# Weight order, ring depth and the places of the weight splits in a graph layer on one TensorE

**Trace summary.** How to read it: one execution, slowest core, us unless ns; L and a number is a source line. 1 busy time by engine, 2 the same in 40 slices (tenths; PEclk the granted TensorE clock), 3 DMA queues, 4 the chain that set the end, 5 groups by cost and what they waited for, 6 DMA issues and landing times.

```text
span 138.9 us, 4252 instructions
## 1 busy us (share of the span) xinstructions
PE 123.3 (89%) x1920; PEld 104.0 (75%) x1920; DVE 73.0 (53%) x151; ACT 47.6 (34%) x82; POOL 15.8 (11%) x46
## 2 busy tenths in 40 slices
PE   6699489998299999999998996599999999959992
PEld 2299458987168997996997664379998999837881
DVE  0644492249901797171769596700123678988131
ACT  3130500081008841001999059112000708974000
POOL 7101406960000000000000000000000070000000
PEclk9999959999959999999999999999999999999999
DMA  4999999989999999999999899580897600000003
GB/s 144 406 422 416 421 418 425 420 324 324 383 415 420 416 413 387 385 314 385 389 347 326 300 432 321 217 302 17 309 333 300 281 0 5 0 0 5 0 24 90
DMA packets 6421, 39.00 MB, mean 281 GB/s; under 512 B 1210, under 2 KB 1674, under 8 KB 1796
## 3 DMA queue, kind: packets, MB, share of 16 engines
q1 hardware_dynamic: 6100, 38.49, 71.8%
q10 hardware_dynamic: 304, 0.25, 0.7%
HBM read 38.34 MB, written 0.39 MB: 279 GB/s over the span
## 4 chain that ended last, share of the span: by engine, by line
issue 61%; DMA 9%; PE 8%; POOL 6%; ACT 5%; DVE 5%; POOLq 2%; SPq 1%
DMA ring<-weights 9%; POOL hot L373 6%; ACT w_hi L393 3%; PE aux L834 2%; PE aux L836 2%; PE aux L835 2%; POOLq L63 2%; DVE w_lo L602 2%; SPq L317 1%; ACT L477 1%; ACT q L427 1%; ACT w_hi L397 1%; PE acc L836 1%; PE acc L834 1%; DVE xn L629 1%
## 5 line engine op out<-in xcount | busy, mean ns | idle before, releaser
L596 DVE TENSOR_TENSOR w_lo<-ring,w_hi 128x2048 fp32r<-128x2048 f32 x11 | 25.1, 2284 | 1.7 <-ACT w_hi L393 1.7
L771 PE MATMUL acc<-k,ring 128*64 128x96 f32 x512 | 22.3, 247 | 0.0
L771 PEld LDWEIGHTS acc<-k,ring 128*64 128x64 f32 x512 | 21.4, 137 | 1.0 <-issue 0.7
L393 ACT CAST w_hi<-ring 128x2048 fp32r<-128x2048 f32 x11 | 20.7, 1897 | 2.7 <-DMA ring<-weights 2.5
L834 PE MATMUL stat<-w_hi,h_hi 128*96 128x512 f32 x16 | 8.0, 500 | 5.5 <-DVE w_lo L596 3.3
L771 PE MATMUL acc<-xc,ring 128*64 128x96 f32 x256 | 11.4, 247 | 1.1 <-DMA ring<-weights 1.1
L771 PEld LDWEIGHTS acc<-xc,ring 128*64 128x64 f32 x256 | 10.7, 137 | 2.0 <-DMA ring<-weights 1.6
L378 POOL TENSOR_TENSOR rstd_n<-rscr_n,mhalf 96x1 f32<-96x1 f32 x1 | 2.5, 2547 | 81.9 <-DVE rscr_n L694 81.9
L771 PE MATMUL acc<-q,ring 128*64 128x96 f32 x256 | 11.4, 247 | 0.0
L771 PEld LDWEIGHTS acc<-xn,ring 128*64 128x64 f32 x256 | 10.7, 137 | 0.9 <-issue 0.9
L771 PE MATMUL acc<-xn,ring 128*64 128x96 f32 x256 | 11.2, 247 | 0.0
(11 more groups left out here) (182 smaller groups left out, 185.1 us busy)
## 6 DMA issues: line engine op xcount, KB each, us to landing
ring<-weights SPq DMA_DIRECT2D x36, 1024.0 KB, 9.0
x_sb<-xT SPq DMA_DIRECT2D x1, 240.0 KB, 3.0
out<-v2n_all SPq DMA_DIRECT2D x1, 192.0 KB, 2.1
out<-v2n_all SPq DMA_DIRECT2D x2, 96.0 KB, 1.7
x_sb<-xT ACTq DMA_DIRECT2D x1, 144.0 KB, 3.2
b_all<-b ACTq DMA_DIRECT2D x3, 32.0 KB
cols_sb<-cols SPq DMA_DIRECT2D x1, 56.0 KB, 12.4
ecol<-edge_cols SPq DMA_DIRECT2D x1, 18.0 KB, 11.5
```

The source lines that it names most:

```text
L393: act.copy(w_hi[:, parts_of(c)], ring[:, c % RING]).then_inc(hi_done, 1)
L596: dve.tensor_tensor(w_lo[:, parts_of(c)], ring[:, c % RING], w_hi[:, parts_of(c)].bitcast(F32), ALU.subtract).then_inc(lo_done, 1)
L771: last = nc.tensor.matmul(to[j:j + STRIP, first:first + N], w[:, j:j + STRIP], rhs, start=start, stop=stop)
```

**Timings so far.**

| what | us |
|---|---|
| median of 2 runs | 140.32 (139.03 to 141.62) |
| profiled execution, its own time | 140.6 |
| its span, first to last instruction | 138.9 |
| PE busy, share of the span | 123.3, 89% |
| PEld busy | 104.0, 75% |
| DVE busy | 73.0, 53% |
| ACT busy | 47.6, 34% |
| POOL busy | 15.8, 11% |
| the weight queue's packets, share of 16 engines' span | 71.8% |

**Task.**

```
xn  = layernorm(x)
q, k, v = xn @ Wq.T + bq, xn @ Wk.T + bk, xn @ Wv.T + bv
q2, k2, v2 = q @ Wiq.T + biq, k @ Wik.T + bik, v @ Wiv.T + biv      # 16 heads of 64
mask[src, dst] = softplus(type weight)[edge type - 1], elsewhere -inf   # 1536 edges, the last of a pair counts
x1  = x + (softmax(q2 k2.T / 8 + mask) @ v2) @ Wo.T + bo
h   = layernorm(x1)
out = x1 + sum over 8 experts of gate_e * (gelu(h @ W1_e + b1_e) @ W2_e + b2_e)   # gates: top 2 of 8
```

**Change tried.** The order of the chunks changes in two places: Wq's last chunk moves ahead of Wv's first (places 3 and 4), and Wiv's last chunk and Wo's first change places (23 and 24). The ring grows from 8 to 10 buffers; the room comes from tiles that now share memory (`xn` with `q2`, `v` with `xc`, `ao` with `k`, `x1` with `q2`) and a smaller `scratch`. Wv's first two chunks (now 4 and 8) are both split in halves. The biases are fetched after chunk 1 instead of 3, the edges after 2 instead of 3, the late rows after 6 instead of 5. TensorE makes the keys of the edges ahead of Wv's first chunk. The second half of attention (`attend(1)`) stands between the third and the last tile of Wo's second chunk, and the transposes of the last four heads just ahead of that chunk. The splits of chunks 20, 21, 32, 33 and 34 stand earlier on ScalarE and VectorE, as does the split of the new chunk 24.

```diff
-ORDER = [(WQ, 0), (WQ, 1), (WQ, 2), (WV, 0), (WQ, 3), (WK, 0), (WK, 1), (WK, 2), (WV, 1), (WK, 3)]
+ORDER = [(WQ, 0), (WQ, 1), (WQ, 2), (WQ, 3), (WV, 0), (WK, 0), (WK, 1), (WK, 2), (WV, 1), (WK, 3)]
 ORDER += [(WIQ, 0), (WIQ, 1), (WV, 2), (WIK, 0), (WIK, 1), (WIQ, 2), (WV, 3), (WIQ, 3), (WIK, 2), (WIK, 3)]
-ORDER += [(m, i) for m in (WIV, WO, W1, W2) for i in range(CPM)]
+ORDER += [(WIV, 0), (WIV, 1), (WIV, 2), (WO, 0), (WIV, 3), (WO, 1), (WO, 2), (WO, 3)]
+ORDER += [(m, i) for m in (W1, W2) for i in range(CPM)]
...
-EARLY = (3,)
+EARLY = (4, 8)
...
-RING = 8
+RING = 10
...
-            early_split_hi(3)
+            early_split_hi(4)
...
-            split_hi(8)
+            early_split_hi(8)
...
             split_hi(16)
+            split_hi(20)
+            split_hi(21)
             value_rows(1)
             softmax_exp(0)
             softmax_exp(1)
             value_hi(1)
-            split_hi(20)
-            split_hi(21)
             split_hi(22)
+            split_hi(24)
             softmax_exp(2)
             probT_copy(0)
             probT_copy(1)
             v2n_copy(0)
             softmax_exp(3)
-            split_hi(23)
             probT_copy(2)
             probT_copy(3)
             v2n_copy(1)
+            split_hi(32)
+            split_hi(33)
             act.wait_ge(x1_centered, 4)
             act.activation(x1_sq[:, :, :], x1c[:, :, :], ACT.Square).then_inc(x1_squared, 1)
-            split_hi(32)
+            split_hi(34)
...
             evacuate(10)
+            split_lo(20)
             scores(0)
             scores(1)
             evacuate(11)
-            value_tiles(1)
-            value_lo(1)
+            split_lo(21)
             normalise(0)
             normalise(1)
             evacuate(12)
-            split_lo(20)
+            value_tiles(1)
+            value_lo(1)
             evacuate(13)
-            split_lo(21)
+            split_lo(22)
             scores(2)
             scores(3)
-            split_lo(22)
+            split_lo(24)
             normalise(2)
             normalise(3)
-            split_lo(23)
             attention_sum(0)
             attention_sum(1)
+            split_lo(32)
+            split_lo(33)
...
             hidden(0)
-            split_lo(33)
+            split_lo(34)
             weigh(0)
-            split_lo(34)
             hidden_lo(0)
...
             pair_chunk(2, xc)
-            pe.wait_ge(x_lo_done, 1)
-            pe.wait_ge(evac, 1)
-            split_chunk(3, x_hi, x_lo, stat)
-            pair_chunk(4, xc)
+            pair_chunk(3, xc)
+            pe.wait_ge(rows_ready, 1)
+            for i in range(3):
+                nc.tensor.matmul(aux[i][:, :], key_w[:, :], erow_b[:, 512 * i:512 * (i + 1)],
+                                 start=True, stop=True).then_inc(keys_done, 1)
+            pe.wait_ge(x_lo_done, 1)
+            pe.wait_ge(evac, 1)
+            split_chunk(4, x_hi, x_lo, stat)
...
             split_chunk(22, v_hi, v_lo, iv_bank[1])
             attend(0)
-            split_chunk(23, v_hi, v_lo, iv_bank[1])
             probs_transposed(2)
-            probs_transposed(3)
...
-            quad_chunk(24, wo_low, ao, ready_heads)
-            attend(1)
-            quad_chunk(25, wo_high, ao)
+            quad_chunk(23, wo_low, ao, ready_heads)
+            split_chunk(24, v_hi, v_lo, iv_bank[1])
+            probs_transposed(3)
+
+            def heads_before_last_tile(t, last):
+                if t == KG - 2:
+                    attend(1)
+
+            quad_chunk(25, wo_high, ao, after_tile=heads_before_last_tile)
             quad_chunk(26, wo_low, ao, ready_heads)
```

More of the change, by code:

```diff
@@ L78, in gnn_ffn_kernel @@
         xc = sb("xc", [P, KT, N])
-        xn = sb("xn", [P, KT, N])
         q = sb("q", [P, KT, N])
         k = sb("k", [P, KT, N])
-        v = sb("v", [P, KT, N])
         q2 = sb("q2", [P, KT, N])
@@ L90, in gnn_ffn_kernel @@
         sq = k2
-        ao = v
-        x1 = xc
+        xn = q2
+        v = xc
+        ao = k
+        x1 = q2
         x1c = k
-        x1_sq = q2
+        x1_sq = k2
         x_hi, x_lo = h_hi, h_lo
@@ L106, in gnn_ffn_kernel @@
         gate_diag = prob[0:N, 0:2].rearrange("p g h n -> p (g h) n")
-        scratch = sb("scratch", [P, D])
+        scratch = sb("scratch", [P, P + 2 * N])
         hot = sb("hot", [P, EC * N], BF16)
@@ L317, in _ @@
                 sp.dma_start(ring[:, c % RING], weights[c]).then_inc(w_landed[c % RING], 16)
-                if c == 3:
+                if c == 1:
                     sp.dma_start(cols_sb[:, :, :], cols).then_inc(cols_landed, 16)
+                if c == 2:
                     sp.dma_start(erow[:, :], edge_rows).then_inc(rows_landed, 16)
                     sp.dma_start(ecol[:, :, :], edge_cols).then_inc(edges_landed, 16)
-                if c == 5:
+                if c == 6:
                     for i, b in enumerate((bo, b1)):
@@ L477, in _ @@
             act.activation(ntop[:, :], ntop[:, :], ACT.Gelu)
-            split_hi(33)
             act.wait_ge(gateT_done, 1)
@@ L481, in _ @@
             gelu(0)
-            split_hi(34)
             hidden_hi(0)
@@ L625, in _ @@
             evacuate(0)
-            early_split_lo(3)
-            evacuate(1)
             for i in range(2):
                 dve.tensor_tensor(quad(xn, i), quad(xc, i), of_token(rstd[:, 0], KG), ALU.mult).then_inc(xn_ready, 1)
+            evacuate(1)
             evacuate(2)
             edge_codes()
+            early_split_lo(4)
             evacuate(3)
@@ L635, in _ @@
             evacuate(4)
-            split_lo(8)
+            early_split_lo(8)
             dve.wait_ge(late_done, 1)
@@ L694, in _ @@
             dve.tensor_scalar(rscr_n[:, 1:2], stat[0:N, 128:129], EPS, None, ALU.add).then_inc(var_out, 1)
-            split_lo(32)
             dve.wait_ge(rstd_n_ready, 2)
@@ L873, in _ @@
             group_chunk(5, xn, ready_normed)
-            pe.wait_ge(rows_ready, 1)
-            for i in range(3):
-                nc.tensor.matmul(aux[i][:, :], key_w[:, :], erow_b[:, 512 * i:512 * (i + 1)],
-                                 start=True, stop=True).then_inc(keys_done, 1)
             group_chunk(6, xn, ready_normed)
```

**Forecast.** The prediction took the weight stream, landing chunk 20 at 60.8 us, and the chain behind it as the bound. Gains of 2.2 + (2.8 - 0.4) - 1.1 + 1.5 = 5.0 us took 140.6 to 135.6, range 133.0 to 138.4.

**Outcome.** Change in run time: -4.3%.

The changed kernel takes 134.01 us (median; 133.77 to 134.23), the kernel before 141.05 in the same comparison (139.03 to 143.64). The ratio is 0.957, with a 95% interval of 0.953 to 0.961; it leaves out the executions that lie more than 1.5% above their kernel's fastest, among them one of 306 us of the changed kernel, so it is not the quotient of the two medians. The profiled execution took 133.95, with a span of 132.2; it is read against the 140.6 and 138.9 of before.

A forecast was written before the change was run, and what follows sets the result against it.

The forecast's parts named there:

- The stream bounds the middle: Up to chunk 20: the weight stream's landing and the chain behind it set its start, 73.5 against 75.7, gaining 2.2 us.
- Nothing in the change makes the stream faster up to chunk 20: Weight stream up to chunk 20: its landing was taken as 60.8 us in the new kernel as well.
- The first rival: Stream up to chunk 20 lands sooner, some 4 us at most; with half of it, 133.4 us; chance 0.11.
- The wait at the transposes: Second value transposes: TensorE waits about 4 us for ScalarE's value rows, queued behind the copies of chunks 20 and 21.
- 1.4 is below the 1.6 that cost no clock: Early gap at chunk 4's low part: 1.4 us of waiting remains, and both early half-clock stretches go.
- From chunk 20 to Wo's third chunk: Middle stretch of 23.7 us: low-part waits of 2.8 go, a wait of 0.4 for the attention sum comes.
- The stall before the first mean: At Wo's last chunk: TensorE waits 1.1 us for the residual, behind low parts 32 and 33; bounds 0.9 and 2.5.
- The tail: Near the end: the low half of the hidden values is ready over 2 us earlier, so its 1.5 us wait goes.
- The starved rate: Rival, chunks 11 to 20: DMA slows beside copies and subtractions, chunk 20 lands 7 us later, 142.7 us; chance 0.05.
- The memory limit: Rival, weight stream: about 358 GB/s per core makes ten chunks 0.4 us longer each, nearly all gain lost; chance 0.03.
- Half clock where nothing covers it: Rival, new gaps at transposes, chunk 20 and mean: 1.6 us per half-clock stretch, 137.2 us, with two 138.8; chance 0.11.
- The fifth's example: Rival, gain missed, such as chunk 33 landing several us late behind the residual: 138 to 140 us; chance 0.08.

The follow-up runs named there:

- the run with more bytes: The changed kernel with two further transfers, 0.79 MB together, issued in the weight stream right behind chunk 14's: 138.32 us.
- the kernel with both edits: The changed kernel with value rows and tiles ahead of chunk 20's copies and low part, and first residuals ahead of low parts 32 and 33: 130.59 us.
- the earlier values: The changed kernel with value rows and value tiles ahead of chunk 20's copy and low part: 133.36 and 133.47 us; two more executions 135.72 and 136.47.
- the residual first: The changed kernel with the first residuals ahead of the low parts of chunks 32 and 33 on VectorE: 133.45 us.
- the best version: The kernel with both edits, with Wiv's last chunk back ahead of Wo's first and attention's second half between Wo's first two chunks: 128.33 us.

**Why the prediction was right, and where it was wrong.**

- **The stream bounds the middle: right for the changed kernel, wrong for the one before.** In the changed kernel, with 3.8 us more ahead of it, chunk 20 started 3.9 later; with 1.9 us of TensorE's lead taken away nothing changed. The chain from the landing to the start of chunk 20 was forecast with 12.7 us and took 12.5. But the prediction read the landings as the bound of the kernel before, and there chunk 20 lay landed from 60.8 until ScalarE came to its copy at 71.07. With the old order and the early edits alone chunk 20 started 6.7 us sooner, though it landed only 1.3 sooner. What made the landing the bound is the change's own order on ScalarE and VectorE, with the copies and low parts of 20 and 21 ahead of the values.
- **"Nothing in the change makes the stream faster up to chunk 20": wrong.** This is the term that was mis-sized, by 1.3 us: 60.8 forecast, 59.5 measured. The early edits did it: 59.5 with them alone, 60.8 with all but them. What they moved are the places of the small transfers and, through TensorE's lead, the time at which ScalarE issues b2's (28 us before, 19 now); no run separates the two. Before, the stream was slow in two slices near 30 us, now it is in one at 25. The first rival named that mechanism with 4 us as its most and took half; a third came. Moving the same transfers further gave nothing more, so an order that takes the rest away was not found.
- **The wait at the transposes: right in place, 2.4 instead of about 4.** The landing explains 1.3 of it, and TensorE came at 62.2 instead of 61.8.
- **The clock around 66 us, forecast as low: wrong for the profiled execution,** which has full clock after a wait of 2.4; it fell with 4.4 in the run with more bytes. The part of the forecast that mattered, that slack covers it, held.
- **"1.4 is below the 1.6 that cost no clock": not a bound.** Both early stretches at half clock went in the profiled execution. But in five of the twelve kernels with the early split of chunk 4 the profile has one at 21 to 26 us, behind waits for that chunk of 1.2 to 1.5 us. With the swap undone the wait at the transposes covered it (1.1 instead of 2.4); in the kernel with both edits, with values and residuals first, nothing did. (A granted clock of 0.54 also means nearly the whole of the 3.5 us at 1.2 GHz, not half of it; the 1.6 us taken for such a stretch is right.)
- **From chunk 20 to Wo's third chunk: right in sum** (21.3 forecast, 21.5 measured), and so is the new wait for the attention sum (0.4 and 0.3). But its working gave the vanished waits partly to the swap, and the swap has no part in them: without it they stay away, and the stretch takes 20.6.
- **The stall before the first mean: right in cause, 0.6 instead of 1.1,** below the bound of 0.9. VectorE took from the end of attention to the residual what was summed (5.5 against 5.7); TensorE's own work there was some 0.3 us longer than the 4.6 taken. Its danger was named (chunk 33 late), and a ring of eight and the earlier values show it with 5.3 and 2.5.
- **The tail: right,** 1.5 of 1.5.
- **The rivals.** The starved rate falls: the slices of the middle run at 409 to 426 while copies and subtractions run beside them and ten chunks are in the ring. The memory limit falls with the same slices. The Trainium skill, "HBM Reference", Specifications (TRN2), says that a core which streams alone measures well above the 358 GB/s share, about 425; by that the fourth rival had no ground in a kernel on one core, and the trace agrees, with 409 to 426. Half clock where nothing covers it did not come in the changed kernel; it came in the ring of eight, at 2.5 us, and in the kernel with both edits, at 1.2 to 1.6. The fifth's example, chunk 33 several us late, came with the ring of eight.

**What to carry to other kernels.**

When the same engine has to split a weight that has just landed and to pass on a value that is ready, put the ready value first: the copy behind a landing makes everything queued after it wait for the memory. A lead is worth only what the next stall lets through, so look for all stalls up to the end before pricing one; two edits worth 0.6 each were worth 3.4 together. And test each part of a change alone, because a part of it may cost what the others gain.

**What the hardware showed that was not expected.**

- Many executions of the kernel before lie in steps: about 139.0 us with a mean granted clock of 0.988, 140.7 with 0.975, some 1.7 us for what is by the mean clock one stretch at half clock more. In the changed kernel the mean clock was 0.987 in some executions and 1.00 in others at nearly the same time. Where the profiles of its variants at 0.987 show the stretch, it lies ahead of a wait that shrinks (1.1 instead of 2.4 at the transposes with the swap undone, none instead of 1.4 ahead of chunk 20 with the residual first). In the best version it shows again: 128.2 at 1.00, 130.1 at 0.987.
- The length of a gap alone didn't tell whether the clock fell. It was full after 2.4 us in the changed kernel and after 3.3 at chunk 8 with all but the early edits; it was low after 2.2 before the change, after 2.6 in the run with b2 late (chunks 18 and 19 took 7.16), and after 1.2 with the swap undone.
- Two transfers of 96 and 64 rows, 0.79 MB, held a full stream up by 3.8 us, twice the time of their bytes at its rate.

GpSimd's one-column power took 2.55 us before the change and 0.57 now. From the timelines of VectorE and GpSimd, before the change:

```profile
111.63 2.28 DVE L596 TENSOR_TENSOR w_lo<-ring,w_hi 128x2048 fp32r<-128x2048 f32 x1
```

```profile
111.79 2.55 POOL L378 TENSOR_TENSOR rstd_n<-rscr_n,mhalf 96x1 f32<-96x1 f32 x1 [81.87 <-DVE rscr_n L694]
```

and GpSimd in the changed kernel, where no low part runs beside it:

```profile
106.66 0.57 POOL L380 TENSOR_TENSOR rstd_n<-rscr_n,mhalf 96x1 f32<-96x1 f32 x1 [78.24 <-DVE rscr_n L698]
```

Before the change the power began 0.2 us after VectorE's low part and ended 0.4 us behind it (114.34 against 113.91), four times as long as alone. The Trainium skill, "SBUF — State Buffer", SBUF: two separate sides, says that VectorE with two inputs from there and GpSimd lock a pair of ports against each other for a whole instruction. The trace agrees with it, and so does the kernel with the early edits alone, where a low part runs beside the power as well and it took 2.55; in the other twelve it took 0.57.
